# Attention's softmax sums taken through an all-ones square, so that they arrive on all partitions

### What does this kernel compute?

```python
logits = jnp.einsum('bhid,bhjd->bhij', q, k) * D_HEAD ** (-0.5)
a = jax.nn.softmax(logits + alibi + causal[None, None], axis=-1)
o = jnp.einsum('bhij,bhjd->bhid', a, v)
...
shared = jax.nn.silu(xt @ Ws_gate.T) * (xt @ Ws_up.T) @ Ws_down.T
y = y + jax.nn.sigmoid(xt @ Wsg.T) * shared
```

### What does the change do?

The ones matmul takes the whole 128x128 tile of ones instead of one column, so the denominator comes out on all 128 partitions of `psL2`. The reciprocals run on 64 partitions each, straight from PSUM into `ONRM` (which is the tile `SMALLF`). The two float32 matmuls and the copy at the end of a pair are left out. In the shared expert's gate the weight column is repeated 128 times by the host, so that the logit comes out on all partitions, the sigmoid writes the spread gate directly, and a float32 matmul and a copy are left out there, four times.

```diff
-                                        vt_l = mm(psL2[0][0:1, voff:TQ],
-                                                  CONES[:, 0:1], slab, first, last,
+                                        vt_l = mm(psL2[0][:, voff:TQ],
+                                                  CONES[:, :], slab, first, last,
                                                   waits=wl + ((sA, a_exp),),
                                                   inc=True, swkind="l")
...
-                                        vt_l = mm(psL2[1][32:33, voff:TQ],
-                                                  CONES[:, 0:1], slab, first, last,
+                                        vt_l = mm(psL2[1][:, voff:TQ],
+                                                  CONES[:, :], slab, first, last,
                                                   waits=wl + ((sA, a_exp),),
-                                                  tp=(0, 32), inc=True, swkind="l")
+                                                  inc=True, swkind="l")
...
-                            vr = vop("reciprocal", SMALLF[0:1, 0:TQ],
-                                     psL2[0][0:1, 0:TQ],
-                                     waits=((sT, ostate["vt_lA"]),
-                                            (sT, use.get("smf", 0))))
+                            vr = vop("reciprocal", ONRM[0:64, 0:TQ],
+                                     psL2[0][0:64, 0:TQ],
+                                     waits=((sT, ostate["vt_lA"]),))
                             bs(psL2[0], sV, vr)
-                            vr = vop("reciprocal", SMALLF[32:33, 0:TQ],
-                                     psL2[1][32:33, 0:TQ],
+                            vr = vop("reciprocal", ONRM[64:128, 0:TQ],
+                                     psL2[1][64:128, 0:TQ],
                                      waits=((sV, vr), (sT, ostate["vt_l"])))
                             bs(psL2[1], sV, vr)
-                            psR = psL2[0]
-                            vtr = mm(psR[:, 0:TQ], CE64AB[0:1, :],
-                                     SMALLF[0:1, 0:TQ], True, False,
-                                     waits=bw(psR) + ((sV, vr),), swkind="r")
-                            vtr = mm(psR[:, 0:TQ], CE64AB[32:33, :],
-                                     SMALLF[32:33, 0:TQ], False, True,
-                                     waits=((sV, vr),), swkind="r")
-                            use["smf"] = vtr
-                            vrb = vop("tensor_copy", ONRM[:, 0:TQ], psR[:, 0:TQ],
-                                      waits=((sT, vtr),))
-                            bs(psR, sV, vrb)
                             vo = vop("tensor_tensor",
                                      XBC(c)[0:64, tq * TQ:(tq + 1) * TQ],
                                      psOL[0][0:64, 0:TQ], ONRM[0:64, 0:TQ],
                                      ALU.mult,
-                                     waits=((sV, vrb), (sT, ostate["vt_oA"])))
+                                     waits=((sV, vr), (sT, ostate["vt_oA"])))
...
-                        vt = mm(pa[0:1, :], WSGB[:, c:c + 1],
+                        vt = mm(pa[:, :], WSGB[:, c * 128:(c + 1) * 128],
...
-                    a_s = aop("activation", SMALLF[0:1, 0:TQ], pa[0:1, :],
-                              AF.Sigmoid, waits=((sT, vt),))
-                    bs(pa, sA, a_s)
-                    vt = mm(PS[4][:, :], CONER[:, :], SMALLF[0:1, 0:TQ], True, True,
-                            waits=bw(PS[4]) + ((sA, a_s),))
-                    vsg = vop("tensor_copy", SGBr[:, tq * TQ:(tq + 1) * TQ],
-                              PS[4][:, :], waits=((sT, vt),))
-                    bs(PS[4], sV, vsg)
+                    vsg = aop("activation", SGBr[:, tq * TQ:(tq + 1) * TQ],
+                              pa[:, :], AF.Sigmoid, waits=((sT, vt),))
+                    bs(pa, sA, vsg)
```

More of the change, by code:

```diff
@@ L117, in host_prepare @@
     g["ws_d"] = t_(inputs["L1_ffn_Ws_down"])
-    g["wsg"] = t_(inputs["L1_ffn_Wsg"])
+    g["wsg"] = np.ascontiguousarray(
+        np.tile(t_(inputs["L1_ffn_Wsg"]), (1, 128)))
     g["c_ones"] = np.ones((128, 128), np.float32).astype(bf)
@@ L172 @@
     "we_g": [16, D, 512], "we_u": [16, D, 512], "we_d": [16, 512, D],
-    "ws_g": [D, 2048], "ws_u": [D, 2048], "ws_d": [2048, D], "wsg": [D, 1],
+    "ws_g": [D, 2048], "ws_u": [D, 2048], "ws_d": [2048, D], "wsg": [D, 128],
     "c_eye_f32": [128, 128], "c_ones_row_f32": [1, 128],
@@ L242, in build_program @@
         WGB = sb("WGB", [128, NC * 16], BF16)
-        WSGB = sb("WSGB", [128, NC], BF16)
+        WSGB = sb("WSGB", [128, NC * 128], BF16)
         GSCR = sb("GSCR", [128, 64], F32)
@@ L374, in build_program @@
         v_wsgb = dma("gp", "wsgb", WSGB[:, :].rearrange("p (c n) -> p c n", c=NC),
-                     dram["wsg"].rearrange("(c p) n -> p c n", p=128), slow=True)
+                     dram["wsg"].rearrange("(c p) n -> p c n", p=128))
         with contextlib.ExitStack() as pre:
@@ L1534, in moe @@
                                          pa[:, :], 1.0, SGBr[:, sl], ALU.bypass,
-                                         ALU.mult, waits=((sT, vt), (sV, vsg)))
+                                         ALU.mult, waits=((sT, vt), (sA, vsg)))
                                 bs(pa, sV, vv)
```

### What did one profiled run look like?

How to read it: one execution, slowest core, us unless ns; L and a number is a source line. 1 busy time by engine, 2 the same in 40 slices (tenths; PEclk the granted TensorE clock), 3 DMA queues, 4 the chain that set the end, 5 groups by cost and what they waited for, 6 DMA issues and landing times.

```text
span 8052.9 us, 65736 instructions; the slowest of 8 cores (8002.4 to 8052.9 us)
## 1 busy us (share of the span) xinstructions
PE 5148.6 (64%) x17753; PEld 1806.0 (22%) x17753; DVE 2810.5 (35%) x4423; ACT 2009.7 (25%) x3047; POOL 142.8 (2%) x154
## 2 busy tenths in 40 slices
PE   1555768786135857353345766873688888889772
PEld 0211222222011312111111111220233333333230
DVE  2413322121655354454423322235333333332114
ACT  2222334343233132221122343533100000001012
POOL 0000000000000000000000000000000000000000
PEclk8876778787556867665556777885689799999785
DMA  1110000000011414010010000000122222221331
GB/s 44 22 16 11 1 11 1 8 1 11 0 21 26 53 21 42 6 16 6 0 13 11 2 9 8 1 11 7 25 32 32 31 33 32 32 32 22 53 53 42
DMA packets 202993, 160.66 MB, mean 20 GB/s; under 512 B 72873, under 2 KB 192214, under 8 KB 200598
## 3 DMA queue, kind: packets, MB, share of 16 engines
q0 software_dynamic: 199040, 138.65, 12.4%
q1 hardware_dynamic: 3606, 17.79, 0.7%
HBM read 286.69 MB, written 8.39 MB: 37 GB/s over the span
## 4 chain that ended last, share of the span: by engine, by line
PE 54%; DVE 22%; ACT 9%; DMA 7%; issue 6%; DVEq 1%; SPq 0%; ACTq 0%; POOL 0%; POOLq 0%
PE ps L304 35%; PE ps L300 18%; DVE SMALLF L322 5%; ACT SQR L331 3%; DMA WBm<-we_u 3%; DVE B1f L322 2%; DMA WBq<-w_qkv 2%; DVE FQR L322 2%; DVE B4f L322 1%; DVE SCpa L322 1%; DVE B2f L322 1%; ACT HID L331 1%; ACT B1f L331 1%; DVE X L322 1%; DMA WBm<-ws_u 1%
## 5 line engine op out<-in xcount | busy, mean ns | idle before, releaser
L304 PE MATMUL ps<-XB,WBm 128*128 128x512 bf16 x4480 | 1168.4, 405 | 209.7 <-DMA WBm<-we_g 133.5
L331 ACT ACTIVATE SGR<-ps 128x512 bf16<-128x512 f32 x320 | 191.1, 597 | 1809.0 <-PE ps L300 1271.3
L304 PEld LDWEIGHTS ps<-XB,WBm 128*128 128x128 bf16 x4480 | 456.4, 103 | 818.9 <-issue 446.9
L304 PE MATMUL ps<-HPAIR,WBm 128*128 128x512 bf16 x2272 | 565.1, 394 | 62.2 <-DMA WBm<-ws_d 62.2
L304 PE MATMUL ps<-XB,WBf 128*128 128x512 bf16 x896 | 359.3, 569 | 368.1 <-DVE B2f L322 312.8
L331 ACT ACTIVATE PT<-ps,BIASC 128x512 bf16<-128x512 f32 (+3 forms) x640 | 399.4, 624 | 649.8 <-PE ps L300 507.5
L300 PE MATMUL ps<-SMALLF,CE64AB 1*128 1x512 f32 x256 | 261.0, 1120 | 439.2 <-DVE SMALLF L322 429.7
L331 ACT ACTIVATE PT<-ps,BIA 128x512 bf16<-128x512 f32 (+3 forms) x640 | 399.4, 624 | 542.3 <-PE ps L300 337.4
L322 DVE TENSOR_TENSOR ps<-ps,CTRI 128x128 f32<-128x128 f32 x512 | 153.1, 299 | 1032.1 <-PE ps L300 1006.1
L304 PE MATMUL ps<-PT,ARV 128*64 128x512 bf16 (+2 forms) x1152 | 471.9, 410 | 26.9 <-DVE ps L322 15.4
L300 PE MATMUL ps<-PT,CONES 128*1 128x512 bf16 (+3 forms) x1280 | 463.0, 362 | 0.0
(11 more groups left out here) (228 smaller groups left out, 5322.9 us busy)
## 6 DMA issues: line engine op xcount, KB each, us to landing
WBf<-w_ff POOLq DMA_DIRECT2D x32, 1024.0 KB, 9.8
WBq<-w_qkv POOLq DMA_DIRECT2D x32, 512.0 KB, 5.8
WBm<-we_g POOLq DMA_DIRECT2D x16, 1024.0 KB, 15.9
WBm<-we_u POOLq DMA_DIRECT2D x16, 1024.0 KB, 20.1
WBm<-we_d POOLq DMA_DIRECT2D x16, 1024.0 KB, 12.7
X<-x SPq DMA_DIRECT2D x1, 8192.0 KB, 35.7
WBkv<-w_qkv POOLq DMA_DIRECT2D x8, 1024.0 KB, 9.1
WBm<-ws_g POOLq DMA_DIRECT2D x8, 1024.0 KB, 8.4
```

Of the source, the lines that this page charges most:

```text
L304: E.matmul(o, l, r, start=a, stop=b, tile_position=t))
L331: getattr(E, nm)(*a, **k).then_inc(sA.h, 1))
```

### How long did it take before?

| what | value |
|---|---|
| time, two runs | 8043.1 and 8054.1 us, median 8048.6 |
| profiled execution | 8054.45 us; span of its slowest core 8052.9 us |
| PE busy | 5148.6 us (64%) |
| DVE busy | 2810.5 us (35%) |
| ACT busy | 2009.7 us (25%) |
| chain that ended last | PE 54%, DVE 22%, ACT 9%, DMA 7%, issue 6% |
| mean granted clock of TensorE, slowest core | 0.750 |
| pairs of layer 0 / layer 1 | about 575 to 1875 us / 4170 to 5370 us |

### What happened to the run time?

The edit saved 5.7% of the run time.

The changed kernel takes 0.943 of the time before (95% interval 0.938 to 0.949): a median of 7649.9 us in 11 runs against 8078.9 us in 10. The lowest times are 7575.8 and 7974.3 us, a ratio of 0.950. The ratio of 0.943 compares only executions in which neither half of the chip was held at a lower clock, so it is not the quotient of the two medians, 0.947.

A forecast was written before the change was run, and what follows sets the result against it. The prediction took TensorE's wait for VectorE at each pair's end as the bound. Gains of 225 us (64 ends at 3.5), 40 (query blocks), 10 (gate) and 25 (weight loading) sum to 300, from 8048.6 to 7750 us, range 7620 to 7880.

The forecast's parts named there:

- the price of the fallen clock: After TensorE's idle of some 6 us at a pair's end, products run at the 1.2 GHz level: 3 us taken off.
- The path at an end: From a pair's first reciprocal to the next product with V: 7.9 us instead of 14.8, 6.9 earlier; less gained in layer 1.
- the tighter weight loading: Denser weight loading across the kernel: perhaps 25 us gained.
- The ends of query blocks: Where the next work is a projection that waits for nothing: perhaps 40 us more in all.
- The wide ones matmul: The ones matmul fills 128 columns, 1280 times at 0.36 us; denser weight loading was to add 25 us of gain.
- feared way to a slower kernel: Each of 1280 ones matmuls 0.25 us longer: 320 us more, about 8070 us; chance of over 2% slower 0.03.
- The overlap of the scores with the wait: At a pair's end the next scores run at once behind the last ones matmul; no separate size given.
- The gate: The shared expert's gate: perhaps 10 us gained.

### Why the direction was right and the size too small

The main cause of the measured outcome is that at each of the 64 ends of a pair the two float32 matmuls, 4.2 us, no longer stand between VectorE's reciprocals and the next scores. With the old end put back and the ones matmuls left wide, the kernel took 0.996 of the time before, and kept 43 of the 388 us that the stretches between the ends had gained. With the new end, but the next scores held back behind the reciprocals, it lost only 20 of them. The step between these two, in which the float32 matmuls go, is 324 us (the copy that goes with them is estimated at under 10). The forecast had the mechanism and the direction. It summed 300 us; the parts of the traces with no stretch at a granted clock of 0.81 gained 399 us, and the ratio of the timed runs, 0.943 of 8078.9 us, says 459 (416 to 501). So there are two gaps. The first 100 us are terms of the sum that were sized wrong, above all the price of the fallen clock; they are taken up below. By them alone the time would be 8048.6 - 399 = 7650 us, inside the range of 7620 to 7880. The other some 60 us are in no term of the sum, and their cause stays open (see the last section); only with them does the time fall below the range.

- **The path at an end: right in layer 0, too long in layer 1.** The forecast put the product with V at 7.9 us after the first reciprocal, instead of 14.8; in the fourth query block of layer 0 it starts at 8.1. It took the reciprocal's cost for the same on 64 partitions: 3.36 us against 3.35. But in layer 1 the product comes only 5.1 us earlier (13.2 to 8.1), and in the first query block of either layer 5.2 (15.4 to 10.1). Over all 56 ordinary ends it comes 5.7 us earlier; the forecast had 6.5 (its net 3.5 and the 3 for the clock).
- **The price of the fallen clock: the step that failed.** The forecast took 3 us off every end, because the products would run at the 1.2 GHz level. They do, but for a few microseconds: in the fourth query block of layer 0 the first key tile took 1540.94 - 1537.37 = 3.6 us, where a warm one takes 2.2. With TensorE kept busy by extra matmuls in the wait, the ends gained 1.7 to 1.8 us each where the clock stayed up throughout, and 1.3 us on average. Part of even that was paid before: in layer 1 the old kernel ran its first product slow as well (0.61 us). The average ordinary end gained 5.3 us, of which the tighter weight loading is 0.075 us for each of its 10 key tiles, so 4.6 us by itself against the 3.5 forecast: 60 us over 56 ends. Set against the 5.7 us of the path, the clock took off 1.1 us, not 3. That the path was put 0.8 us too long hid part of this miss, which was luck.
- **The ends of query blocks: too small.** The forecast gave each some 8.5 us, 3.5 and 5 more. The six that lie within a layer gained 13 to 18 us. There the next work is a projection, which doesn't wait for the reciprocals: it starts 0.1 us after the last ones matmul's start instead of 11.2 us (1309.26 after 1309.18, and 1429.17 after 1418.00), and its first 16 matmuls run at full speed. Some 35 us more than forecast.
- **The wide ones matmul: right that it doesn't cost, and too small a gain.** The feared way to a slower kernel, 0.25 us more for each of 1280, did not come: its record is 0.02 us longer (385 against 362 ns), and the next score starts 0.23 us after it instead of 0.31. Weight loads now follow it without a pause, and the width by itself gained 43 us with the old end kept and 36 us with the new one, against the 25 forecast.
- **The overlap of the scores with the wait: worth less than it looks.** At an end in layer 0 it moves the product 2.5 us forward (8.1 us after the reciprocal instead of 10.6), but takes the slow phase from the scores to the products. Holding the scores back cost 20 us in all.
- **The gate: 6.5 us against 10.** Its 32 matmuls and what stands between them took 17.7 us (7355.2 to 7372.9) and take 11.2 us (6941.85 to 6953.0); the sigmoid's table load of 1.28 us stayed.

The corrections to the forecast's terms are 60, 35, 18 and -4 us, and -11 us for the last end of each layer: forecast at 8.5 us each, the two show as some 4 and 2 us. They carry 300 to 398 us.

### What carries over to other kernels?

Where an engine waits for another at a seam of a loop, look at what stands in its own queue behind the wait: here the idle time hardly changed, and 4.2 us of small float32 matmuls and scores at half speed behind it were the cost. A row that must be spread over partitions can be made spread by the matmul that sums it, since here an all-ones square took 0.02 us more than an all-ones column and let the next weight load start earlier. A stop of some 6 us cost twice here, in itself and, by 1 to 2 us, in the work after it, and it matters which work that is.

### What did the runs show that was not expected?

- With 56 times 18 matmuls added whose result is thrown away, the stretches between the ends got shorter, 1077.5 to 1039.0 us and 991.1 to 959.3 us, although in layer 1 they held the products back.
- Some cores spend stretches of a few to some 200 microseconds at a granted clock of 0.81, between the 1.2 and the 2.4 GHz level, in dense matmul work as well. Two windows of the kernel before, core 1, in the experts, one with and one without:

```profile
6100.00:6200.00 100.00, 90.06 (x400) 39.23 (x397) 40.02 (x58) 9.55 (x16) 3.26 (x4) 0.95 0.08 11
...
6300.00:6400.00 100.00, 96.67 (x363) 39.40 (x362) 32.72 (x48) 6.57 (x11) 0.00 (x0) 0.80 0.00 1
```

- Does the changed kernel get fewer of these stretches, which would explain the part of the ratio beyond 399 us? More runs speak against it. Averaged over all cores and runs, the thirteen runs of the kernel before that were taken beside the experiments took 8004.1 us, and the twelve of the changed kernel 7609.9: 394 us less. That suggests chance rather than the change, but the two sets were not run together, and the question stays open.
- The reciprocal takes 3.35 us for 512 columns on 1 or on 64 partitions, five times the 0.69 us of a multiply of the same width. Two of them are 6.7 of the 8.1 us from the first reciprocal to the product with V.
